# A graph attention layer with an MLP: one count of steps, an attention epilogue by rows, and one MLP product group per step

### Which function is being tuned?

```python
h = layernorm(x, ln1_g, ln1_b)
Wh = h @ W                                   # 8192 x 64
f_src = Wh @ a[:64, 0]; f_dst = Wh @ a[64:, 0]
e = f_src[:, None] + f_dst[None, :]
e = where(e >= 0, e, 0.2 * e)
att = softmax(where(adj > 0, e, -9e15), axis=1)   # a row with no neighbour: uniform
x = x + (att @ Wh) @ fc_w.T + fc_b
h2 = layernorm(x, ln2_g, ln2_b)
m = gelu(h2 @ fc1_w.T + fc1_b)               # exact gelu, width 1024
return x + m @ fc2_w.T + fc2_b
```

### What was edited?

Every engine now runs one unrolled loop over k, from 0 to 512 + 64, in place of blocks of 32 steps, and the loops in the projection are unrolled. A half n begins at step 16(n + 2), and its events stand at fixed distances c from there, over 41 steps; so events of up to three halves stand in one step. The first product fc1 of the MLP has a step of its own for each of its eight groups, and so has fc2.
The epilogue no longer works on sums that lie by features along the partitions. ScalarE copies the three banks to SBUF, TensorE transposes each of them by four blocks of 128 columns into the scratch bank, and VectorE gathers them there (adding high and low parts) to rows, applies both row factors as columns, adds, and takes the reciprocal of the denominator. TensorE turns the result back (four more transposes), and ScalarE copies it for fc. fc_b, and the mean of Wh times fc_w for rows with no neighbour, come in as two more rows of the weight tile fcw, so that the bias add of GpSimd falls away, and so do the ones-product and the column sums of the denominators and the broadcast loads of the row factors.

```diff
-FC1_AT = (0, 0, 2, 3, 7, 8, 8, 10)
-GELU_AT = (0, 1, 5, 6, 7, 10, 11, 12)
-SPLIT_AT = (2, 4, 5, 5, 8, 12, 12, 12)
-FC2_AT = (1, 4, 6, 7, 10, 11, 13, 14)
-FC_AT = (5, 9)
-X2_AT = (8, 11)
-XN_AT = (10, 12)
-XT_AT = (10, 12)
-HI_AT = (11, 14)
-LO_AT = (12, 15)
-Y_AT = 15
-STORE_AT = 5
-LOAD_AT = 6
-BIAS_AT = 6
+EVAC_AT = 1
+TURN_AT = (1, 3, 5)
+GATHER_AT = (4, 6, 8)
+HP_AT = 8
+HT_AT = 10
+
+FC_AT = (9, 11)
+X2_AT = (12, 14)
+XN_AT = (14, 16)
+XT_AT = (13, 15)
+HI_AT = (15, 17)
+LO_AT = (16, 18)
+FC1_AT = (17, 18, 19, 21, 23, 25, 27, 29)
+GELU_AT = (19, 20, 22, 24, 26, 28, 30, 32)
+SPLIT_AT = GELU_AT
+FC2_AT = (20, 22, 24, 26, 28, 30, 31, 32)
+Y_AT = 35
+STORE_AT = 40
...
+STEPS = NB * NQ
+LAST = STEPS + 4 * HALF
...
+        def halves(k):
+
+            for n in range(k // HALF - 2, k // HALF - 5, -1):
+                if 0 <= n < NS * NB:
+                    yield n, k - HALF * (n + 2)
+
+        def epilogue_step(k):
+
+            return k // NQ - 1, k % NQ
 
...
+                             (fcw[0:F, :], fc_wt), (fcw[F:F + 2, :], fc_b.broadcast_to([2, D]))):
                 sp.dma_start(dst, src).then_inc(consts_in, 16)
...
-            def block_pool(ib, par, attn, steps):
-                for half in range(NS):
...
-                    odd = half % 2
-                    for c in range(HALF):
-                        if front and c == BIAS_AT:
-
-                            if isinstance(ib, int) and ib == 1:
-                                pool.wait_ge(fcb_in, 16)
-                            pool.wait_ge(x_in[odd], ib * 16)
-                            for t in range(TS):
-                                pool.tensor_tensor(x2[odd][:, t, :], x2[odd][:, t, :], fcb_bc, ALU.add
-                                                   ).then_inc(xb_made, 1)
...
+            def mask_pair(k):
+                act.wait_ge(signed, k + (RA + 1))
+                act.wait_ge(masks_free, k + 1)
+                src = sign_ring[:, k % RS, :]
+                act.activation(mpos[:, k % RM, :], src, ACT.Relu, scale=2.0).then_inc(masks, 1)
+                act.activation(mneg[:, k % RM, :], src, ACT.Relu, scale=-2.0).then_inc(masks, 1)
+
+            def evacuate(b):
+
+                act.wait_ge(attn_ps, b + 1)
+                act.wait_ge(hp_ps, b)
+                if b == 0:
+                    act.wait_ge(stage2_read, 2)
+                for dst, src in zip(sums, (ps_pos, ps_neg, ps_den)):
+                    act.copy(dst, src[:, :]).then_inc(sums_made, 1)
+
+            def gelu(n, h):
+                act.wait_ge(f_ps, n * HT + (h + 2))
+                act.wait_ge(m_made, n * HT + (h + 1))
+                act.wait_ge(m_free, n * HT + (h + 1))
+
+                act.activation(gl[:, h % 2, :], ps_f[h % 2][:, 0:SUB], ACT.Gelu,
+                               bias=fc1_bias[:, h:h + 1])
+                act.activation(m_hi[:, h % 2, :], ps_f[h % 2][:, 0:SUB], ACT.Gelu,
+                               bias=fc1_bias[:, h:h + 1]).then_inc(gelu_made, 1)
+
+            def high_half(n, t):
+                act.wait_ge(xt2, n * TS + (t + 2))
+                if t == 0:
+                    act.wait_ge(f_ps, n * HT + 1)
+                act.copy(h2_hi[:, :, t * P:(t + 1) * P],
+                         ps_x[:, :].rearrange("p (k n) -> p k n", k=KT)).then_inc(h2hi_made, 1)
+
+            act.activation(warm[:, 1:2], warm[:, 0:1], ACT.Gelu)
+            for k in range(LAST):
+                if k in WEIGHTS_AT:
+                    high_weights(WEIGHTS_AT.index(k))
+                if k < STEPS:
+                    mask_pair(k)
+                b, e = epilogue_step(k)
+                for n, c in halves(k):
+                    for t in range(TS):
+                        if c == HI_AT[t]:
+                            high_half(n, t)
                     for h in range(HT):
-                        if back and c == GELU_AT[h]:
-                            act.wait_ge(f_ps, n * HT + (h + 2))
-                            act.wait_ge(m_made, n * HT + (h + 1))
-                            act.wait_ge(m_free, n * HT + (h + 1))
-
-                            act.activation(gl[:, h % 2, :], ps_f[h % 2][:, 0:SUB], ACT.Gelu,
-                                           bias=fc1_bias[:, h:h + 1])
-                            act.activation(m_hi[:, h % 2, :], ps_f[h % 2][:, 0:SUB], ACT.Gelu,
-                                           bias=fc1_bias[:, h:h + 1]).then_inc(gelu_made, 1)
-                    for t in range(TS):
-                        if front and c == HI_AT[t]:
-                            act.wait_ge(xt2, n * TS + (TS + t + 2))
-                            if t == 0:
-                                act.wait_ge(f_ps, n * HT + (HT + 1))
-                            act.copy(h2_hi[:, :, t * P:(t + 1) * P],
...
                 dve.sem_inc(weights_made, 1)
                 if p == NT // WT - 1:
                     dve.wait_ge(mean_ps, 1)
-                    dve.tensor_scalar(mean_wh[0:F, :], ps_wh[0][0:F, 0:1], 1.0 / N, None, ALU.mult
-                                      ).then_inc(split_chain, 1)
...
+            def sign(k):
+
+                ib, q = divmod(k, NQ)
+                if q == 0:
+                    dve.wait_ge(s_in[ib % 2], (ib // 2 + 1) * 16)
+                dve.wait_ge(masks, 2 * k + 2)
                 for u in range(PAIR):
                     j = PAIR * q + u
-                    ins = dve.tensor_scalar(sign_ring[:, q % RS, u * BLK:(u + 1) * BLK], s_bc[:, par, :],
+                    ins = dve.tensor_scalar(sign_ring[:, k % RS, u * BLK:(u + 1) * BLK], s_bc[:, ib % 2, :],
                                             negd[:, j:j + 1], 0.5, ALU.is_ge, ALU.subtract)
                 ins.then_inc(sign_made, 1)
-                if q == NQ - 1:
-                    dve.wait_ge(sign_made, ib * NQ + NQ)
...
             def epilogue(ib, q):
...
-                if q == 0:
-                    dve.wait_ge(attn_ps, ib + 1)
-                    dve.wait_ge(ac_in, ib * 32 + 32)
-                    dve.wait_ge(comb_free, ib + 1)
-                    dve.tensor_tensor(comb, a_bc, ps_pos[:, :], ALU.mult).then_inc(epi_chain, 1)
-                    dve.tensor_tensor(tmp, c_bc, ps_neg[:, :], ALU.mult).then_inc(epi_chain, 1)
-                    dve.wait_ge(epi_chain, e + 1)
-                    h = P // 2
-                    dve.tensor_tensor(a_bc[0:h, :], a_bc[0:h, :], ps_den[0:h, :], ALU.mult).then_inc(den_parts, 1)
-                    dve.tensor_tensor(a_bc[h:P, :], c_bc[h:P, :], ps_den[h:P, :], ALU.mult).then_inc(den_parts, 1)
-                if q == 1:
...
-                    dve.wait_ge(den_parts, ib * 2 + 2)
-                    dve.sem_inc(attn_ps_free, 1)
-                    dve.wait_ge(epi_chain, e + 2)
-                    dve.tensor_tensor(comb, comb, tmp, ALU.add).then_inc(epi_chain, 1)
-                if q == 3:
-                    dve.wait_ge(den_col, ib + 1)
-                    dve.tensor_scalar(no_nb[:, :], ps_x[:, 0:TB], 0.0, None, ALU.is_equal).then_inc(epi_chain, 1)
+                if q in GATHER_AT:
+                    i = GATHER_AT.index(q)
+                    dve.wait_ge(sums_ps, 3 * ib + i + 1)
+                    if i < 2:
+                        dve.tensor_reduce(acc[:, :, i, 0:F], ps_x[:, :].rearrange("p (t h f) -> p t f h", h=2, f=F),
+                                          AX_X, ALU.add).then_inc(epi_chain, 1)
+                        dve.wait_ge(epi_chain, e + i + 1)
+                        dve.sem_inc(gathered, 1)
+                    else:
+                        pieces = ps_x[:, :].rearrange("p (t c u r) -> p t c u r", c=2, u=PAIR, r=32)[:, :, :, :, 0:3]
+                        dve.tensor_reduce(acc[:, :, :, F], pieces, AX_XY, ALU.add).then_inc(epi_chain, 1)
+                        dve.wait_ge(epi_chain, e + 3)
+                        dve.sem_inc(gathered, 1)
+                        rows = acc.rearrange("p t c f -> p (t c) f")
+                        scale = ac[:, ib * TB:(ib + 1) * TB, :].rearrange("p t c -> p (t c)")
+                        dve.tensor_tensor(rows, rows, scale.unsqueeze(2).broadcast_to([P, 2 * TB, G]), ALU.mult
+                                          ).then_inc(epi_chain, 1)
+                if q == GATHER_AT[2] + 1:
                     dve.wait_ge(epi_chain, e + 4)
-                    dve.tensor_tensor(den1[:, :], no_nb[:, :], ps_x[:, 0:TB], ALU.add).then_inc(epi_chain, 1)
+                    if ib > 0:
+                        dve.wait_ge(hp_ps, ib)
+                    dve.tensor_tensor(hp[:, :, 0:G], acc[:, :, 0, :], acc[:, :, 1, :], ALU.add).then_inc(epi_chain, 1)
                     dve.wait_ge(epi_chain, e + 5)
-                    dve.sem_inc(den_col_read, 1)
+                    dve.tensor_scalar(hp[:, :, G], hp[:, :, F], 0.0, None, ALU.is_equal).then_inc(epi_chain, 1)
+                    dve.wait_ge(epi_chain, e + 6)
+                    dve.tensor_tensor(den1[:, :], hp[:, :, F], hp[:, :, G], ALU.add).then_inc(epi_chain, 1)
```

(246 more changed lines are left out.)

293 lines of the change are left out of this document (92 added, 201 removed).

### Where does the old version spend its time?

One profiled execution on the slowest core, in us unless ns is written; L12 is line 12 of the kernel. 1 busy time (PEld: TensorE's weight loads), 2 busy tenths in 40 slices (PEclk: granted clock), 3 DMA queues, 4 the chain that ended last, 5 costly groups with the idle time before them and its releaser, 6 DMA issues.

```text
span 1809.3 us, 28066 instructions
## 1 busy us (share of the span) xinstructions
PE 1672.7 (92%) x10254; PEld 1232.8 (68%) x10286; DVE 1588.0 (88%) x2405; ACT 1297.7 (72%) x1733; POOL 455.9 (25%) x414
## 2 busy tenths in 40 slices
PE   6976679999999999999999999999999999999998
PEld 5873336766776767677667767676776677676777
DVE  7869899999989899999999999999999999989931
ACT  3546578777877777777778777777777787777822
POOL 1130102222223232222212222322232222322222
PEclk9977689999999999999999999999999999999999
DMA  5515666565556656565666556565656555555510
GB/s 201 196 56 199 216 205 215 182 225 186 192 189 193 208 194 215 182 224 178 224 188 199 192 175 213 192 216 182 226 177 226 188 191 192 199 197 198 181 47 24
DMA packets 96105, 338.53 MB, mean 187 GB/s; under 512 B 11747, under 2 KB 12067, under 8 KB 93926
## 3 DMA queue, kind: packets, MB, share of 16 engines
q1 hardware_dynamic: 95974, 336.82, 55.7%
HBM read 319.90 MB, written 16.88 MB: 186 GB/s over the span
## 4 chain that ended last, share of the span: by engine, by line
PE 46%; DVE 34%; issue 11%; POOL 4%; ACT 3%; DMA 1%; SPq 0%; DVEq 0%; ACTq 0%; PEldq 0%; POOLq 0%
PE bank L969 14%; DVE arena L704 13%; DVE arena L716 10%; PE bank L953 8%; PE bank L897 6%; PE bank L898 6%; PE bank L907 4%; PE bank L850 3%; POOL rstd L441 2%; DVE stats L766 2%; POOL m_lo L446 2%; DVE arena L763 2%; PE bank L836 1%; ACT mneg L524 1%; PE bank L942 1%
## 5 line engine op out<-in xcount | busy, mean ns | idle before, releaser
L716 DVE SCALAR_TENSOR_TENSOR arena<-arena 128x1024 bf16<-128x1024 int32 x512 | 690.0, 1348 | 27.7 <-DMA arena<-in_adj_tiles 9.1
L523 ACT ACTIVATE mpos<-arena 128x1024 fp32r<-128x1024 bf16 x512 | 542.6, 1060 | 232.3 <-DVE arena L716 228.1
L524 ACT ACTIVATE mneg<-arena 128x1024 fp32r<-128x1024 bf16 x512 | 536.3, 1048 | 0.0
L704 DVE TENSOR_SCALAR arena<-arena,negd 128x512 bf16<-128x512 f32 x1024 | 512.7, 542 | 22.1 <-ACT mneg L524 19.1
L897 PE MATMUL bank<-mpos,wpos 128*128 128x512 f32 x1024 | 449.1, 439 | 67.0 <-ACT mneg L524 38.5
L446 POOL TENSOR_TENSOR m_lo<-arena,m_hi 128x256 fp32r<-128x256 f32 x256 | 216.1, 849 | 835.7 <-ACT m_hi L533 835.7
L898 PE MATMUL bank<-mneg,wneg 128*128 128x512 f32 x1024 | 411.0, 401 | 0.0
L897 PEld LDWEIGHTS bank<-mpos,wpos 128*128 128x128 f32 x1024 | 197.6, 193 | 158.4 <-ACT mneg L524 76.5
L531 ACT ACTIVATE arena<-bank,fc_bias 128x256 f32<-128x256 f32 x256 | 118.8, 464 | 185.5 <-PE bank L953 140.7
L969 PE MATMUL bank<-fc_hi,m_hi 128*128 128x512 f32 x512 | 224.6, 439 | 27.3 <-POOL m_lo L446 26.3
L898 PEld LDWEIGHTS bank<-mneg,wneg 128*128 128x128 f32 x1024 | 198.9, 194 | 42.7 <-issue 11.1
(11 more groups left out here) (113 smaller groups left out, 1693.6 us busy)
## 6 DMA issues: line engine op xcount, KB each, us to landing
arena<-in_adj_tiles SPq DMA_DIRECT2D x512, 512.0 KB, 3.9
xin<-in_x SPq DMA_DIRECT2D x16, 1024.0 KB, 4.8
arena<-in_x SPq DMA_DIRECT2D x32, 512.0 KB, 4.9
out<-arena SPq DMA_DIRECT2D x32, 512.0 KB, 5.4
arena<-sac_dram SPq DMA_DIRECT2D x49, 256.0 KB, 8.2
arena<-in_fc_wt SPq DMA_DIRECT2D x2, 2048.0 KB, 9.9
fcw<-in_fc_wt SPq DMA_DIRECT2D x2, 128.0 KB, 3.1
arena<-in_fc_b SPq DMA_DIRECT2D x1, 256.0 KB, 4.4
```

Of the source, the lines that this page charges most:

```text
L523: act.activation(mpos[:, q % RM, :], src, ACT.Relu, scale=2.0).then_inc(masks, 1)
L524: act.activation(mneg[:, q % RM, :], src, ACT.Relu, scale=-2.0).then_inc(masks, 1)
L704: ins = dve.tensor_scalar(sign_ring[:, q % RS, u * BLK:(u + 1) * BLK], s_bc[:, par, :], negd[:, j:j + 1], 0.5, ALU.is_ge, ALU.subtract)
L716: dve.scalar_tensor_tensor(out=sign_ring[:, q % RS, :], in0=adj_ring[:, q % RA, :], scalar=0.0, in1=sign_ring[:, q % RS, :], op0=ALU.is_gt ...
```

### How long did it take before?

| | before |
|---|---|
| median of 3 runs (lowest to highest) | 1812.93 us (1811.88 to 1818.19) |
| the profiled execution | 1811.12 us, span 1809.3 us |
| granted TensorE clock, mean | 0.975 |
| TensorE (PE) busy | 1672.7 us, 92% |
| VectorE (DVE) busy | 1588.0 us, 88% |
| ScalarE (ACT) busy | 1297.7 us, 72% |
| GpSimd (POOL) busy | 455.9 us, 25% |

### What did the forecast say?

The prediction took TensorE to bound the steady part and summed 1812.9 - 15 (gelu wait) + 8 (transposes net) - 3 (start) - 6 (remaining waits) to about 1797 us, range 1768 to 1822.

### What happened to the run time?

The kernel now needs 3.0% less time.

The kernel after takes 1754.41 us (median of 4 runs, 1752.89 to 1767.48) against 1812.41 us for the kernel before in the same comparison; the ratio is 0.9695, with a 95% interval of 0.9664 to 0.9726. The profiled execution took 1752.89 us, its span was 1751.1 us, the mean granted clock 0.968.

What follows compares the result with a forecast made beforehand.

Steps and rivals of the forecast that it cites:

- TensorE bounds the kernel: Steady part: TensorE busy about 96% of the middle 543 us, VectorE 93%; some 3.8 us of TensorE idle per block.
- About 15 of the 22.7 us of the gelu wait come back: TensorE's waits for gelu's low half, 271 to 1628 us: spreading product groups one per step returns about 15 us.
- VectorE isn't the bound, so its relief only keeps it ahead: Row epilogue: VectorE gains about 2.5 us of slack per block, which only keeps it ahead of TensorE.
- The wait for the banks stays at 0.8 us: Freeing the attention banks: three ScalarE copies, one product group of cover; the 0.8 us wait per block stays.
- The transposes cost 0.5 us per block net: TensorE's epilogue work: sixteen transposes come, ones-product and four column sums go; about +0.5 us per block, 8 us in all.
- Perhaps 3 us from the start, and the tail as it was: Start and tail: bias add off GpSimd and unrolled projection save perhaps 3 us; tail stays three halves of MLP.
- The strongest way to the other side: the four chains over the scratch bank: Turn, gather, turn, heads: TensorE loses 1.5 us more per block, 24 us, about 1821 us; slower by over 0.5%: 0.18.
- 6 us for all others: TensorE's remaining waits: the smoother order may take 6 us from them.
- The direction: Whole kernel: faster by over 0.5%, chance 0.61; within 0.5% had 0.21, slower by over 0.5% had 0.18.

### Why was the prediction wrong?

**The main cause.** In both kernels TensorE is the limit, and the change won by taking waits in in-order queues out of its way. A block of 32 steps went from 99.2 to 95.5 us. The greatest single piece that was measured, 1.9 us per block, is the split of one gelu group, which stood in GpSimd's queue behind the power of the next half's rows, and that waited for VectorE. With only this split moved two steps earlier the kernel before fell from 1812.1 to 1784.8 us, 27 us where the whole change gives 58. The second piece is VectorE's full-width operations in the old epilogue. With these cut to 32 columns as well, which leaves most of the scaling out, a block of the old kernel took 95.8 us, another 1.5 us less, about half of it the wait for the banks (0.8 us). That cut takes 3.5 us per block off these operations. The change takes the epilogue's VectorE operations from 5.2 to 3.5 us per block, 1.7 us less, so its own gain there is probably below 1.5 us, but no run shows it. The last 0.3 us per block, and how the rest divides between the tables, the epilogue and the bias add taken off GpSimd, were not separated: the new tables were not run in the kernel before.

**"TensorE bounds the kernel": right.** With twelve transposes per block of the kernel after done twice, the time rose from 1754.4 to 1773.0 us and a block by 1.3 us, 0.11 us for each of them.

**"About 15 of the 22.7 us of the gelu wait come back": the term was mis-sized.** All of it came back and more: moving that one split gave 27 us. The prediction's row gives idle time only, 1.70 us for the wait of the kernel before at 965 us. But the last multiplication ahead of it began at 964.93 us and the next one at 967.03 us, 2.10 us apart, where such multiplications follow each other in 0.23 us while nothing waits. So this wait of 1.70 us idle cost 1.87 us: the multiplication ahead of it, recorded at 0.40 us, is not overlapped by the next. Summed over 435 to 1605 us, the change took idle time from 3.46 to 0.93 us per block and busy time from 95.7 to 94.6 us per block (busy 1129.16 us over 11.8 blocks, 1158.65 over 12.25). For the part in the busy time the prediction had no term.

**"VectorE isn't the bound, so its relief only keeps it ahead": this step failed.** The relief was put at zero, on the ground that VectorE's mean load is 93% and TensorE's 96%. But seven VectorE operations, 4.7 us per block, added to the kernel after at the first steps of the epilogue, cost 29 us (1783.1 us); the same seven in steps 20 to 26 of the block cost nothing (1753.2 us). And narrowing the operations of the old epilogue gave 1.5 us per block, as told above. Load on VectorE costs where a queue that TensorE needs hangs on it. In the run with the early operations that was ScalarE: its masks waited 2.49 us for VectorE, the copies that free the banks stood behind them, and TensorE idled 1.26 us. The old epilogue stood at the same steps.

**"The wait for the banks stays at 0.8 us": too high.** In the kernel after TensorE is idle for 0.3 us at the start of a block, where 0.8 us stood before. The view puts this down to TensorE's own instruction ahead, but the multiplication begins 0.4 us after the last of ScalarE's three copies ends (904.25 against 903.86 us in one block), so the copies are the likely cause. The place is fragile: with the seven early operations the idle time grew to 1.3 us.

**"The transposes cost 0.5 us per block net": too much.** The prediction took the busy time of the lines. By the starts of the instructions, four transposes take 0.35 us and delay the multiplication behind the next by 0.08 us, 0.44 us together, so the sixteen new ones cost 1.75 us per block. Twelve transposes more per block took 1.3 us, the same price. Counted alike, the column sums (0.81 and 0.09 us) and the ones-product (0.46 and 0.41 us) that fell away took 1.77 us. The net is about nothing, where the sum had 8 us.

**"Perhaps 3 us from the start, and the tail as it was": about right.** The attention began 1.9 us earlier and its third block 4.6 us earlier, and the last block with the tail took 3.4 us less.

**"The strongest way to the other side: the four chains over the scratch bank": it did not happen, but it is real.** With the old spacing of gelu, split and products put into the kernel after, it took 1962.3 us, 8% more than before. In a block TensorE waited 3.4 us for a split and 3.3 us for the copy of the heads, and its granted clock was at half behind such a wait. The new tables leave two or three steps between a first product and its gelu, and one or two between seven of the eight splits and their second products.

**The sum.** Of the 51 us of TensorE's idle time between 271 and 1628 us the prediction priced two waits and gave 6 us for all others, put the relief of VectorE at nothing, and charged 8 us for new work that costs nothing net. The direction was right, which it had given a chance of 0.61; the gain came out 3.6 times as large (58 against 16 us).

### What carries over to other kernels?

When several engines run static in-order schedules, look for an instruction that a bound engine needs and that stands behind one that waits for somebody else; moving it can be one number in a table. Price a wait from start to start of the bound engine's instructions, not by its idle time alone. Work on an engine that is not the bound cost nothing here where it stood free, and 29 us where the bound engine's next event hung on it, so ask for the place of the work and not for its mean load.

### What did the hardware show?

VectorE's multiply of mask and adjacency takes 1.22 us while GpSimd is idle and 1.63 us on average while GpSimd runs a tensor operation beside it (205 and 127 of them between 435 and 1605 us of before; 1.22 and 1.55 us after). It matters who starts first. Of those that overlapped a split in before, 104 began behind it and took 1.62 us, the split 0.82 us; 11 began ahead of it and took 1.23 us, as if alone, and the split took 1.49 us. While GpSimd computes only its narrow power, it stays at 1.23 us. Two of them from before, where GpSimd's split shown above runs from 957.25 to 958.26 us:

```profile
957.70 1.65 DVE L716 SCALAR_TENSOR_TENSOR arena<-arena 128x1024 bf16<-128x1024 int32 x1
960.52 1.22 DVE L716 SCALAR_TENSOR_TENSOR arena<-arena 128x1024 bf16<-128x1024 int32 x1
```

The Trainium skill, in the page "GPSIMD Engine Reference", section "Key points", says that GpSimd shares its SBUF interfaces with VectorE, and that VectorE's instructions with two SBUF inputs contend with it. This operation has two such inputs, and the trace agrees. The normalising of the rows reads one tensor and two columns from SBUF and was slowed too; no row here shows in what mode it ran. It went from 0.86 us beside a tensor operation of GpSimd and 0.54 us without, in before, to 0.53 us after, where none of them runs beside one. So the new schedule and the removed bias add also gave VectorE some time back that is in no count of its operations: between 435 and 1605 us its busy time fell by 3.8 us per block (92.2 to 88.4), and the epilogue's operations account for 1.7 of them. What this is worth to the kernel's time no run shows.
